# Picked-table blocks that begin at more different tiles, no extra gathers for the last two tiles, and another order of the last windows in a DLRM interaction and tower kernel

**Profile.** One profiled execution on the slowest core, in us unless ns is written; L12 is line 12 of the kernel. 1 busy time (PEld: TensorE's weight loads), 2 busy tenths in 40 slices (PEclk: granted clock), 3 DMA queues, 4 the chain that ended last, 5 costly groups with the idle time before them and its releaser, 6 DMA issues.

```text
span 409.5 us, 12612 instructions
## 1 busy us (share of the span) xinstructions
PE 346.1 (85%) x5732; PEld 296.1 (72%) x5732; DVE 215.4 (53%) x171; ACT 130.9 (32%) x233; POOL 267.5 (65%) x288
## 2 busy tenths in 40 slices
PE   0877879999999999999999899999999924788426
PEld 0876867888888788787888688988887723577325
DVE  5898499896656466794668257753540110011001
ACT  3667431151424251423323341424152310304100
POOL 6777777777777777777777777777777777400000
PEclk9989899999999999999999999999999985989658
DMA  7966345163125312352216221441262253130030
GB/s 200 240 159 137 100 123 159 56 132 94 53 67 128 97 55 66 72 147 58 69 54 145 75 70 54 105 117 55 72 132 91 59 128 95 42 65 0 5 57 1
DMA packets 44996, 37.21 MB, mean 91 GB/s; under 512 B 33467, under 2 KB 38661, under 8 KB 44943
## 3 DMA queue, kind: packets, MB, share of 16 engines
q1 hardware_dynamic: 34308, 17.78, 19.0%
q0 software_dynamic: 8960, 18.37, 16.2%
q10 hardware_dynamic: 1675, 0.26, 0.4%
HBM read 30.19 MB, written 6.20 MB: 89 GB/s over the span
## 4 chain that ended last, share of the span: by engine, by line
PE 74%; DVE 8%; DMA 7%; issue 6%; SPq 2%; ACT 2%; ACTq 0%; DVEq 0%
PE featP L570 15%; PE featP L571 15%; PE workP L600 13%; PE workP L621 12%; PE workP L628 7%; PE featP L583 6%; DVE onehot L415 5%; PE workP L617 4%; DMA scratch<-gram 3%; DMA zT<-scratch 2%; DVE hot_lo L430 2%; PE idsP L543 2%; DMA embT<-table 1%; SPq L260 1%; SPq L269 1%
## 5 line engine op out<-in xcount | busy, mean ns | idle before, releaser
L344 POOL DMA_INDIRECT rows<-table,idx_all x280 | 266.6, 952 | 86.5 <-issue 82.3
L415 DVE TENSOR_TENSOR onehot<-idsP,rowid 125x1536 fp32r<-125x1536 f32 (+4 forms) x105 | 177.7, 1743 | 21.0 <-PE featP L571 19.8
L570 PE MATMUL featP<-onehot,hot_hi 125*128 125x512 f32 (+2 forms) x370 | 136.0, 374 | 12.6 <-DVE hot_lo L430 6.6
L571 PE MATMUL featP<-onehot,hot_lo 125*128 125x512 f32 (+2 forms) x370 | 132.2, 364 | 0.0
L570 PEld LDWEIGHTS featP<-onehot,hot_hi 125*128 125x128 f32 x370 | 71.7, 194 | 23.6 <-DVE hot_lo L430 7.1
L571 PEld LDWEIGHTS featP<-onehot,hot_lo 125*128 125x128 f32 x370 | 71.8, 194 | 7.4
L621 PE MATMUL workP<-zT,w_sb 126*128 126x256 f32 (+1 forms) x216 | 53.5, 389 | 21.8 <-DMA zT<-scratch 21.8
L600 PE MATMUL workP<-embT 128*32 128x27 f32 x4096 | 56.2, 198 | 17.9 <-issue 12.6
L600 PEld LDWEIGHTS workP<-embT 128*32 128x32 f32 x4096 | 47.1, 113 | 31.3 <-issue 29.1
L621 PEld LDWEIGHTS workP<-zT,w_sb 126*128 126x128 f32 x216 | 42.1, 214 | 28.5 <-DMA zT<-scratch 23.2
L350 DVE COPY gram<-workP 128x432 f32<-128x432 f32 x16 | 9.7, 607 | 98.1 <-PE workP L600 93.2
(11 more groups left out here) (31 smaller groups left out, 95.9 us busy)
## 6 DMA issues: line engine op xcount, KB each, us to landing
scratch<-gram SPq DMA_DIRECT2D x28, 189.0 KB
rows<-table,idx_all POOLq DMA_INDIRECT x280
zT<-scratch SPq DMA_DIRECT2D x21, 126.0 KB
embT<-table SPq DMA_DIRECT2D x3, 560.0 KB
w_sb<-table SPq DMA_DIRECT2D x2, 560.0 KB
w_sb<-w SPq DMA_DIRECT2D x1, 1024.0 KB
w_sb<-table SPq DMA_DIRECT2D x2, 448.0 KB
h1T<-table SPq DMA_DIRECT2D x2, 448.0 KB
```

The costliest lines, as they stand in the source:

```text
L344: nc.gpsimd.indirect_dma_start(rows[:, slot, m, :], None, tables[(COLD + HOT)[GROUP * g + m]], bass.IndirectOffsetOnAxis(ap=idx_all[:, k, ...
L415: nc.vector.tensor_tensor(onehot[:, j % 3, 0:hi - lo, 0:cols], idsP[0:HP, p % 2, 0:cols].unsqueeze(1).to_broadcast([HP, hi - lo, cols]), r ...
L570: nc.tensor.matmul(acc, hot_hi[n][:, c, :], columns, start=c == 0, stop=False)
L571: last = nc.tensor.matmul(acc, hot_lo[n][:, c, :], columns, start=False, stop=c == CUT[n] - 1)
```

**Timings so far.**

| | before |
|---|---|
| time, median of 3 runs | 413.83 us (412.84 to 415.11) |
| profiled execution's own time | 411.35 us |
| its span | 409.5 us |
| mean granted TensorE clock | 0.946 |
| PE busy | 346.1 us (85%) |
| DVE busy | 215.4 us (53%) |
| ACT busy | 130.9 us (32%) |
| POOL busy | 267.5 us (65%) |

**Reference program.**

```python
e = jnp.stack([tbl_f[ids[:, f]] for f in range(26)], axis=1)        # 2048 x 26 x 128
all_emb = jnp.concatenate([bottom_output[:, None, :], e], axis=1)    # 27 features
gram = jnp.einsum('bfd,bgd->bfg', all_emb, all_emb)
z = gram[:, _TRIU_I, _TRIU_J]                                        # 351 products a row
h = jnp.concatenate([z, r_bottom_output], axis=1)                    # 479
h = jnp.maximum(h @ W_top1 + b_top1, 0.0)                            # 512
h = jnp.maximum(h @ W_top2 + b_top2, 0.0)                            # 256
y = h @ W_top3
```

**Change tried.** The blocks of the ten tables begin at other tiles: 46 blocks where there were 40, with 2 to 5 of them beginning at each tile from 1 to 15 where up to 7 did. Some blocks are one tile long. Tiles 14 and 15 no longer gather eight of the ten tables (16 indirect DMAs and their transposes); these are picked too. Tables are loaded in another order, and one passes through another buffer. In every window two steps stand directly beside the products. The towers of the last chunks are moved: chunk 6 (tiles 12 and 13) and chunk 7 (tile 14) have most of their tower behind the products of tile 15, and only chunk 8's tower follows them. The last chunk uses free halves of `botT` and `zT` of its own, so that it need not wait for the chunk before. Matmuls of a step are written as generators, but are run one step after the other, as before.

```diff
-EVEN_A, EVEN_B = [0, 3, 7, 11], [0, 2, 5, 9, 13]
-ODD_A, ODD_B = [2, 4, 8, 12], [2, 6, 10]
 HOT = [9, 2, 21, 4, 22, 7, 8, 24, 12, 13]
-STARTS = [ODD_A, ODD_A, ODD_B, ODD_B, EVEN_A, EVEN_A, EVEN_A, [0, 2, 6, 10], EVEN_B, EVEN_B]
+STARTS = [[2, 4, 8, 12], [2, 5, 9, 13], [2, 6, 10, 14], [2, 3, 7, 11, 15], [0, 1, 5, 9, 13], [0, 3, 7, 11, 15],
+          [0, 3, 7, 11, 15], [0, 2, 6, 10, 14], [0, 1, 5, 9, 13], [0, 4, 8, 12]]
...
-EXTRA = {0: 1, 1: 1, 14: 2, 15: 2}
+EXTRA = {0: 1, 1: 1}
...
-LOADED = [5, 6, 8, 4, 7, 9, 0, 1, 2, 3]
-RAW_AT = ["E0", "E1", "E2", "W2", "H1", "GR", "W2", "W1", "H1", "W1"]
+LOADED = [4, 8, 7, 5, 6, 9, 0, 3, 2, 1]
+RAW_AT = ["E0", "E1", "E2", "W1", "GR", "HT", "W2", "W1", "H1", "W1"]
...
+def part(c):
+
+    at = P if c == LAST else 0
+    return (c - 1 if c == LAST else c) % 2, slice(at, at + P * len(CHUNKS[c]))
...
         def window(t):
...
-            middle = steps[-1:]
-            steps = steps[:-1]
-            mixed = []
-            while len(turns) > 2:
-                mixed += turns[:1] + steps[:1]
-                turns, steps = turns[1:], steps[1:]
-            return mixed + turns + steps + [("gram", t, 0)] + middle + [("gram", t, 1)] + late
+            steps, (first, second) = steps[:-2], steps[-2:]
+            mixed = []
+            for x in turns(t):
+                mixed += [x] + steps[:1]
+                steps = steps[1:]
+            return mixed + steps + [beside(("gram", t, 0), first), first, beside(("gram", t, 1), second), second] + late
...
+        def last_windows():
+
+            c = LAST - 3
+            rows, picks = turns(NT - 2), picks_from(NT - 1)
+            a, b = ("gram", NT - 2, 0), ("gram", NT - 2, 1)
+            steps = [rows[0], picks[0], rows[1], picks[1]] + rows[2:] + picks[3:]
+            steps += [beside(a, picks[2]), picks[2], beside(b, ("hidden2", c, 0)), ("hidden2", c, 0), ("y", c, 0)]
+            rows = turns(NT - 1)
+            a, b = ("gram", NT - 1, 0), ("gram", NT - 1, 1)
+            x = ("hidden1", c + 1, 1)
+            steps += rows[:1] + [("hidden1", c + 1, 0)] + rows[1:] + [a, x, b]
+            steps += [("hidden2", c + 1, 0), ("hidden1", c + 2, 0), ("y", c + 1, 0), ("hidden1", c + 2, 1),
+                      ("hidden2", c + 2, 0), ("y", c + 2, 0)]
+            return steps + [("hidden1", LAST, 0), ("hidden1", LAST, 1), ("hidden2", LAST, 0), ("y", LAST, 0)]
...
             def regroup(c):
-                shared = c == len(CHUNKS) - 1
+                shared = c == LAST
...
-                    sp.wait_ge(work_full, WORK[("hidden1", c - 1, 1)] + 1)
+                    sp.wait_ge(work_full, WORK[("hidden1", c - 2 if shared else c - 1, 1)] + 1)
...
-                if kind == "gram" and y == 1 and x + 1 < NT:
-                    stage(x + 1)
+                for t in range(NT - 1):
+                    if step == BESIDE[("gram", t, 1)]:
+                        stage(t + 1)
```

More of the change, by code:

```diff
@@ L57 @@
 FIRST.sort(key=lambda b: LOADED.index(b[0]))
-LATER = sorted([b for b in blocks() if b[1] > 0], key=lambda b: b[1])
+LATER = sorted([b for b in blocks() if b[1] > 0], key=lambda b: (b[1], LOADED.index(b[0])))
 PICKS = FIRST + LATER
 NPICK = len(PICKS)
-assert [b[0] for b in PICKS[:NHOT]] == LOADED
+FIRST_PICK = [next(p for p, b in enumerate(PICKS) if b[0] == n) for n in LOADED]
+assert FIRST_PICK == sorted(FIRST_PICK)
 CHUNKS = [[2 * c, 2 * c + 1] for c in range(7)] + [[14], [15]]
@@ L66 @@
 CN = 2 * P
+LAST = len(CHUNKS) - 1
 SHIFTS = 14
@@ L141, in dlrm_tower @@
                "H1": h1T[0:HP, :, :].rearrange("p c n -> p (c n)"),
-               "GR": gram[0:HP, :, :].rearrange("p j g -> p (j g)")}
+               "GR": gram[0:HP, :, :].rearrange("p j g -> p (j g)"),
+               "HT": hotT[0:HP, 0:GROUP, :].rearrange("p n b -> p (n b)")}
         raw = [RAW[RAW_AT[k]][:, 0:CUT[n] * P] for k, n in enumerate(LOADED)]
@@ L173, in dlrm_tower @@
         gram_out = sem("gram_out")
-        z_in = sem("z_in")
+        z_in = [sem(f"z_in_{b}") for b in range(2)]
         y_stored = [sem(f"y_stored_{b}") for b in range(2)]
@@ L181, in tower_steps @@
             steps = []
-            for c, tiles in enumerate(CHUNKS):
-                if len(tiles) == 2 and t == tiles[-1] + 1:
+            for c, tiles in enumerate(CHUNKS[:LAST - 2]):
+                if t == tiles[-1] + 1:
                     steps += [("hidden1", c, 0)]
[L185 to L188, removed]
@@ L189, in tower_steps, with turns, picks_from, beside @@
-            return steps
+                if t == tiles[-1] + 2:
+                    steps += [("hidden1", c, 1)] + ([("hidden2", c, 0), ("y", c, 0)] if c < LAST - 3 else [])
+            return steps
+        def turns(t):
+            return [("turn", t, g) for g in range(NGROUP + EXTRA.get(t, 0))]
+        def picks_from(t):
+            return [("pick", p, 0) for p in range(NPICK) if PICKS[p][1] == t]
+        BESIDE = {}
+        def beside(gram, other):
+            BESIDE[gram] = other
+            return gram
@@ L191, in window @@
         def window(t):
-            picks = [("pick", p, 0) for p in range(NPICK) if PICKS[p][1] == t + 1]
+            picks, tower = picks_from(t + 1), tower_steps(t)
+            late = [x for x in tower if x[0] == "y"]
+            tower = [x for x in tower if x[0] != "y"]
             steps = []
[L195 to L201, removed]
@@ L202, in window @@
-            turns = [("turn", t, g) for g in range(NGROUP + EXTRA.get(t, 0))]
-            if t >= NT - 2:
-                mixed = []
[L205 to L210, removed]
@@ L211, in window @@
-            steps = [x for x in steps if x[0] != "y"]
-            middle = steps[-1:]
-            steps = steps[:-1]
-            mixed = []
-            while len(turns) > 2:
-                mixed += turns[:1] + steps[:1]
-                turns, steps = turns[1:], steps[1:]
-            return mixed + turns + steps + [("gram", t, 0)] + middle + [("gram", t, 1)] + late
-        def prologue():
-            steps = []
[L223 to L229, removed]
@@ L231, in dlrm_tower @@
-        STEPS = prologue() + [x for t in range(1, NT) for x in window(t)] + tower_steps(NT)
+            while picks or tower:
+                steps += picks[:1] + tower[:1]
+                picks, tower = picks[1:], tower[1:]
+            steps, (first, second) = steps[:-2], steps[-2:]
+            mixed = []
+            for x in turns(t):
+                mixed += [x] + steps[:1]
+                steps = steps[1:]
+            return mixed + steps + [beside(("gram", t, 0), first), first, beside(("gram", t, 1), second), second] + late
@@ new lines, in first_window @@
+        def first_window():
+            picks, rows = picks_from(0), turns(0)
+            steps = []
+            for k, x in enumerate(picks):
+                steps += [x] + (rows[k // 2:k // 2 + 1] if k % 2 == 1 else [])
+            first, second = picks_from(1)
+            return (steps + rows[len(picks) // 2:]
+                    + [beside(("gram", 0, 0), first), first, beside(("gram", 0, 1), second), second])
+        def last_windows():
[11 more added lines that the diff above has]
+            return steps + [("hidden1", LAST, 0), ("hidden1", LAST, 1), ("hidden2", LAST, 0), ("y", LAST, 0)]
@@ L232, in dlrm_tower @@
+        STEPS = first_window() + [x for t in range(1, NT - 2) for x in window(t)] + last_windows()
         FEAT = {x: k for k, x in enumerate(x for x in STEPS if x[0] in ("pick", "turn"))}
@@ L268, in read_pairs @@
                 src = scratch[c % 2, at:at + KI * (NF + 1) * Q * n].rearrange("(i s x) -> i s x", i=KI, x=Q * n)
-                eng.dma_start(zT[0:K, kt, 0:Q * n], src[:, 0:SHIFTS, :]).then_inc(z_in, 16)
+                eng.dma_start(zT[0:K, kt, part(c)[1]], src[:, 0:SHIFTS, :]).then_inc(z_in[c % 2], 16)
         @block.sync
@@ L276, in load_bottom @@
             def load_bottom(c):
-                n = P * len(CHUNKS[c])
                 at = P * CHUNKS[c][0]
-                sp.dma_start(botT[:, c % 2, 0:n], bottom[:, at:at + n]).then_inc(bottom_in[c % 2], 16)
+                sp.dma_start(botT[:, c % 2, :], bottom[:, at:at + CN]).then_inc(bottom_in[c % 2], 16)
             def load_table(k):
@@ L289, in _ @@
                 if RAW_AT[k] in RAW_AT[:k]:
-                    sp.wait_ge(lo_ready, RAW_AT.index(RAW_AT[k]) + 1)
+                    sp.wait_ge(lo_ready, max(i for i in range(k) if RAW_AT[i] == RAW_AT[k]) + 1)
                 load_table(k)
@@ L319, in _ @@
                     regroup(CHUNK_OF[x])
-                elif kind == "hidden1" and y == 1 and x + 2 < len(CHUNKS):
+                elif kind == "hidden1" and y == 1 and x + 2 < LAST:
                     sp.wait_ge(work_full, WORK[step] + 1)
@@ L439, in _ @@
                 kind, x, y = step
-                if kind == "pick" and x + 1 < NHOT:
-                    make_lo(x + 1)
+                if kind == "pick" and x + 1 in FIRST_PICK:
+                    make_lo(FIRST_PICK.index(x + 1))
```

(106 more changed lines are left out.)

**Effect.** The kernel now needs 10.1% more time.

| | before | changed |
|---|---|---|
| time, median of 4 runs | 414.47 us (412.84 to 417.87) | 456.12 us (454.37 to 460.01) |
| ratio to before | | 1.101 (95% interval 1.090 to 1.111) |
| profiled execution, its span | 411.35, 409.5 us | 460.01, 458.2 us |
| PE busy | 346.1 us | 382.2 us |
| PE idle (span less busy) | 63.4 us | 76.0 us |

The account below looks back on a forecast made before the run. The prediction took TensorE to bound the kernel and summed +40 - 2 (saved transposes) - 26 - 9 - 2 - 2 to about -1 us. Holding the one-tile price for an upper one, it chose -2.5 us: 411.3 us, range 403 to 420.

Parts of the forecast that it names:

- Only the start and the end leave room: Whole kernel: TensorE is busy 234.2 of 240 us in the middle; only start (18.8 us idle) and end (38.8) leave room.
- -2 us for the 5.8 us idle in the middle: Between 60 and 300 us: some of TensorE's 5.8 us idle time may go, counted as -2 us.
- +40 us: Picks on TensorE: wider matmuls add about 18 us, 116 new one-tile matmuls 22 us at 0.19 us each.
- The price per tile column, 0.107 us: Pick matmuls on TensorE: the old ones cost 136.0 + 132.2 us over 2512 tile columns, so 0.107 us each.
- -26 and -9 us: Last 110 us: idle falls from 38.8 to 10 to 15 us, -26 us; full clock instead of 0.83, -9 us.
- "-2 us" at the start: Start of the kernel: VectorE builds slightly fewer and narrower one-hots, which gains 2 us.
- The strongest way to the other side: Middle without slack takes all 40 us, gaps at the end keep 20 us idle: 421 us; chance of slower 0.28.

**Why the prediction was wrong.**

The main cause of the measured outcome, +42 us, is the new order of the steps in the windows of tiles 1 to 13, and not the added pick work. With that order taken back alone, and the new blocks, the fewer gathers and the new last windows kept, the kernel took 399.9 us, 17 us less than the kernel before beside it (417.1 us); the changed kernel took 456.1 us, 42 us more than the one before beside it (414.5 us).

- "Only the start and the end leave room", and the sum had -2 us for the 5.8 us idle in the middle. This step failed. The prediction took the full TensorE of the middle (234.2 of 240 us busy) for a property of the amount of work, while it was a property of the order, which the change rewrote. No term of the sum asked what each wait of the middle would have in front of it. In the changed kernel the idle time between 60 and 300 us is 34.2 us, the granted clock there is 0.94 and not 1.00, and the stretch from the products of tile 1 to those of tile 13 takes 318.0 us and not 247.7.
- Two places in that order make nearly all of it. The first is hidden1(c,0), the first tower step of a chunk, which needs the products regrouped in zT. It stood between the halves of the next products, behind all picks of its window, and moved to second place, behind a single pick of its window. The products' way through memory is not over by then: six waits for zT, 21.7 us, with a clock of 0.59 to 0.79 over the 8 us behind each. With that step alone put at the end of its window, in exchange for a pick, the kernel took 424.9 us and not 456.1.
- The second place is the one before the products. The picks left over stood between the last transposes and the products, and the change put them beside and behind the products. TensorE then waits before the products of nearly every tile until ScalarE has copied the last transposes (13.0 us in 14 gaps). One pick or tower step put back in that place gave another 18 to 20 us (to 405.0 us, and TensorE's idle time before the products from 22.2 to 9.3 us). Moving y away from hidden2 gave only 4 to 6 us.
- "+40 us" of TensorE work was mis-sized. With the new blocks in the order of before TensorE was busy 17.4 us longer (363.5 against 346.1 us); this holds the saved transposes and part of what the better clock of the end gave back. The price per tile column, 0.107 us, came from durations that overlap: a 512-wide pick matmul has a duration of 0.39 us, but at full clock the next one starts 0.23 us later, which is 0.057 us per tile column. Three-tile picks start 0.17 us apart, two-tile ones 0.12 and one-tile ones 0.11, and not 0.19: the duration of their weight load does not set the pace either. Worked out from these distances, an estimate for the added picks is 22 us, of which the one-tile ones are 13. The Trainium skill (page "TensorE: Matmul & The Clock Gate", sections "Single matmul latency" and "Back-to-back issue gap") keeps latency and spacing apart in the same way; worked out from its formulas for an isolated bfloat16 matmul of 512 columns at full clock, an estimate is 379 ns for the one and 216 ns for the other. The trace is near both (0.39 and 0.23 us). For a stream of weight load and matmul pairs the second section gives 131 ns, and this trace does not agree: 0.23 us.
- "-26 and -9 us" for the end, less idle time and a better clock: both came. From the products of tile 13 on TensorE idled 11.4 us where it had idled 36.2 (24.8 less), at a granted clock of 0.97 and not 0.76. But picks moved into this stretch too, and its busy time rose by 3.5 us, so it shrank by 21 us (79.3 to 58.2), and by 23.5 us with the middle mended. The new blocks with fewer gathers and the order of before shortened it to 66.4 us, the new last windows to 55.8.
- "-2 us" at the start: 0.6 us.
- The strongest way to the other side, "all 40 us land on the path, and 20 us of idle time stay: 421 us", named no change of the middle's order, and so it was too small by 35 us as well. It was refuted as a mechanism: all the added picks are in the kernel of 399.9 us.
- The two errors have opposite signs. With the estimate of 22 us in place of 40 the same sum would have come to about -19 us, and with the order of the middle kept the chip shows -17 us. That they lie so close is partly luck, since the terms were not measured one by one.

Open: what TensorE does in the few gaps of about 2 us within and behind the products for which the trace shows no cause (for one, 1.98 us between the first half of the products and the pick behind it); how much of the last 5 to 7 us, between 405.0 and 399.9 us, belongs to y, to three transposes in a row or to the moment at which ScalarE gathers the next tile; and what the new order alone costs with the old blocks. With them hidden1(c,0) came early in three windows and not six, and waited three times (12.0 us); the middle of the one profiled run lost 38 us, but the times, 412.2 to 423.8 us beside 417.1, give no sign.

**What to carry to other kernels.**

In a kernel with one static order, list for each wait of the bottleneck engine what work the new order puts between the wait's producer and its consumer, and do so where the engine is busiest: busy for 234 of 240 us says that the present order hides the waits, not that there are none. Here a step that needs a round trip through memory belonged at the end of its window (31 us), and something long and independent between the last producer of a tile's features and the burst that reads them (18 to 20 us). Price a stream of matmuls by the distance between starts in the chain, never by mean duration times count.

**What the runs showed of the hardware.**

Gaps of 2.4 to 4.9 us in an otherwise full TensorE cost more than themselves: behind each of the six waits for zT in the changed kernel the granted clock was 0.59 to 0.79 over 8 us, a mean of stretches at 0.50 and at 1.00. Three gaps of 1.6 to 2.4 us in or behind the products were followed by 0.63 to 0.79. Behind gaps of 0.8 us before the products it stayed at 1.00. At the lower level 512-wide picks started 0.43 us apart and not 0.23. With the six waits gone TensorE was idle for 20.0 us less, and the same matmuls were busy for 13.9 us less. Pick matmuls with float32r operands ran 0.23 us apart at 512 columns, 0.17 at 384, 0.12 at 256 and 0.11 at 128, at full clock, although each weight load between them is recorded with about 0.19 us.
